# A hybrid Mamba, SSD and expert-FFN block on eight cores: ScalarE's list reordered, a third PSUM bank for expert units, three state products moved to VectorE

### Which function is being tuned?

```python
x = x + mamba(layernorm(x))
x = x + ffn(layernorm(x))
x = x + ssd(layernorm(x))
x = x + ffn(layernorm(x))

# mamba: 16 states for each of 256 channels
delta = softplus(dBC[..., :64] @ dt_proj_w.T + dt_proj_b)
deltaA = exp(delta[..., None] * A)                 # the decays
BX = (delta * xc)[..., None] * Bm[:, :, None, :]   # u * B, the injected term
hs = scan(deltaA, BX)                              # h = a h + b, along the tokens
y = einsum('blhn,bln->blh', hs, Cm) + D * xc
out = y * silu(z) @ out_proj_w.T

# ffn: every expert on every token, two of eight weighted
h = einsum('td,edf->etf', xf, expert_w) + expert_b[:, None, :]
combined = einsum('etf,te->tf', silu(h), full_w)
```

### What was edited?

ScalarE's list, GpSimd's and parts of TensorE's are put in another order. GpSimd makes the second half's u (`second_u`) after step 12 of the first half, where it made it after step 13, and takes `split.low(0)` in the second half. The expert units that run during the first FFN pair rotate over three banks (spare and the two front banks) where they had two (the front banks). Since the turned u of the second half lay in the spare bank, ScalarE now copies it once into an SBUF tile (`take_u(1)`) and scales it from there. Steps 12, 14 and 15 of the second half leave `BY_PE`: VectorE multiplies them, and TensorE and ScalarE no longer make them.

```diff
--- before.py
+++ after.py
@@ -456,7 +456,7 @@
         mm.then_inc(self.s_r, n)
 
     def bank_no(self, unit):
-        n = 2 if unit < self.n_few else len(self.h_banks)
+        n = 3 if unit < self.n_few else len(self.h_banks)
         return len(self.h_banks) - n + unit % n
 
     def h_bank(self, unit):
@@ -704,7 +704,7 @@
 
     HT, XC, CV, Z, DBC, DT, BT, UT, GT = range(9)
     WARM_UP = 12
-    BY_PE = (8, 10, 12, 13, 14, 15, NS + 3, NS + 5, NS + 7, NS + 9, NS + 11, NS + 12, NS + 13, NS + 14, NS + 15)
+    BY_PE = (8, 10, 12, 13, 14, 15, NS + 3, NS + 5, NS + 7, NS + 9, NS + 11, NS + 13)
     with ExitStack() as ctx:
         def sb(name, shape, dt=F32):
             return ctx.enter_context(nc.sbuf_tensor("m_" + name, shape, dt))
@@ -810,7 +810,7 @@
 
 
         ffn.use_banks(turn_bank, {i: mix_bank for i in range(NT - 1)}, mix_bank,
-                      [spare[:], Bps[:, 1].rearrange("p i t -> p (i t)"), front[0][:], front[1][:]])
+                      [Bps[:, 1].rearrange("p i t -> p (i t)"), spare[:], front[0][:], front[1][:]])
 
         xn = ffn.s[:, 0, 0:NT].rearrange("p (h t) d -> p h t d", h=2)
         block = ctx.enter_context(nc.Block())
@@ -823,7 +823,7 @@
         bias.whole = g[0:bias.E + 2]
 
 
-        u_turned = g[:].rearrange("p k t -> p (k t)")
+        u_turned = (g[:].rearrange("p k t -> p (k t)"), y2[:].rearrange("p k t -> p (k t)"))
         b_diag = hT[:].rearrange("p i (k t) -> p i k t", k=TB)
         scaled_u = [tile[:].rearrange("p k t -> p (k t)").rearrange("p (t d) -> p t d", t=TB) for tile in (sp_in, hT)]
         by_token = yps[:].rearrange("p k t -> p (k t)").rearrange("p (t d) -> p t d", t=TB)
@@ -836,7 +836,7 @@
 
         B_TURNED, U_TURNED, DIAGONAL = range(3)
         operands = [(B_TURNED, 0), (U_TURNED, 0), (DIAGONAL, 8), (DIAGONAL, 10), (DIAGONAL, 12), (DIAGONAL, 13), (DIAGONAL, 14),
-                    (B_TURNED, 1), (DIAGONAL, 15)] + [(DIAGONAL, step) for step in BY_PE if step >= NS]
+                    (B_TURNED, 1), (DIAGONAL, 15), (U_TURNED, 1)] + [(DIAGONAL, step) for step in BY_PE if step >= NS]
 
         def operand(kind, of):
             return operands.index((kind, of)) + 1
@@ -962,22 +962,23 @@
             bias.take_parts(pool)
             for n in range(NS):
                 read_out(0, n)
-                if n == NS - 3:
-                    second_u()
-                if n == 6:
+                if n == 7:
                     split.take_root(pool)
                 if n == 10:
                     split.bias_row(pool)
-                    split.low(pool, 0)
+                if n == NS - 4:
+                    second_u()
             for n in range(NS - 1):
                 read_out(1, n)
+                if n == 0:
+                    split.low(pool, 0)
                 if n == 2:
                     split.low(pool, 1)
-                if n == 4:
+                if n == 3:
                     ffn.scales(pool, 0)
                 if n == 5:
                     split.low(pool, 2)
-                if n == 6:
+                if n == 7:
                     split.low(pool, 3)
             ffn.diagonals(pool, 0)
             ffn.diagonals(pool, 1)
@@ -1113,7 +1114,7 @@
                 for t in range(TB):
                     for k in range(KD):
                         if h == 0:
-                            mm = nc.tensor.matmul(bank[:, k, t * P:(t + 1) * P], u_turned[:, t * D + k * P:t * D + (k + 1) * P],
+                            mm = nc.tensor.matmul(bank[:, k, t * P:(t + 1) * P], u_turned[0][:, t * D + k * P:t * D + (k + 1) * P],
                                                   b_diag[:, at % 2, t, :], start=(t == 0 and k == 0),
                                                   stop=(t == TB - 1 and k == KD - 1), skip_group_check=True)
                         else:
@@ -1220,8 +1221,8 @@
             broadcast_B(2)
             front_pieces = {0: lambda: second_conv(0, 2), 1: lambda: second_conv(2, 4), 2: lambda: (second_conv(4, 5), turn_u(0)),
                             3: lambda: (second_conv(5, 6), z_by_token(1, 0)), 4: lambda: second_conv(6, 7),
-                            5: lambda: (add_up(), second_conv(7, 8)), 6: lambda: z_by_token(1, 1),
-                            8: lambda: x_proj(1), 10: lambda: (accumulate_skip(0), turn_b(1), dt_proj(1)), 14: lambda: turn_u(1)}
+                            5: lambda: second_conv(7, 8), 6: lambda: z_by_token(1, 1), 7: lambda: add_up(),
+                            8: lambda: x_proj(1), 9: lambda: (turn_b(1), dt_proj(1)), 10: lambda: accumulate_skip(0), 14: lambda: turn_u(1)}
             for n in range(NS):
                 step_of_scan(0, n)
                 if n in front_pieces:
@@ -1249,13 +1250,12 @@
                 ffn.experts(pe, i, j)
 
             def fill():
-                keep_busy(nc, front[1][:, 0:P], ident, 3)
-
-            ffn_pieces = {1: lambda: turn_g(0), 3: lambda: out_proj(0), 4: lambda: (accumulate_skip(1), fill()), 6: lambda: fill(),
-                          5: lambda: (pe.wait_ge(split.s_step, 3), turn_pair(0)),
-                          7: lambda: (pe.wait_ge(bias.placed, 96), ffn.router(pe, 0, 2), experts(0, 0)),
-                          9: lambda: experts(0, 1), 11: lambda: experts(0, 2),
-                          12: lambda: experts(0, 3), 13: lambda: experts(1, 0)}
+                keep_busy(nc, spare[:, 0:P], ident, 4)
+
+            ffn_pieces = {1: lambda: turn_g(0), 2: lambda: out_proj(0), 3: lambda: fill(),
+                          4: lambda: (accumulate_skip(1), fill()), 5: lambda: (pe.wait_ge(split.s_step, 3), turn_pair(0)),
+                          6: lambda: fill(), 7: lambda: (pe.wait_ge(bias.placed, 96), ffn.router(pe, 0, 2), experts(0, 0)),
+                          9: lambda: experts(0, 1), 10: lambda: experts(0, 2), 12: lambda: experts(0, 3), 14: lambda: experts(1, 0)}
             for n in range(NS):
                 step_of_scan(1, n)
                 if n in ffn_pieces:
@@ -1345,9 +1345,9 @@
                 nc.scalar.activation(b_turned[:, h], bank_of(h, BT)[:, 0:TB * 2 * NS].rearrange("p (t n) -> p t n", t=TB),
                                      ACT.Copy).then_inc(s_inj, 1)
 
-            def take_u():
-                act.wait_ge(s_full, full(0, UT))
-                nc.scalar.activation(u_turned, bank_of(0, UT), ACT.Copy).then_inc(s_inj, 1)
+            def take_u(h):
+                act.wait_ge(s_full, full(h, UT))
+                nc.scalar.activation(u_turned[h], bank_of(h, UT), ACT.Copy).then_inc(s_inj, 1)
 
             def take_g(h):
                 act.wait_ge(s_full, full(h, GT))
@@ -1356,11 +1356,10 @@
             def scale_u(step):
 
                 n, at = step - NS, BY_PE.index(step)
-                act.wait_ge(s_full, full(1, UT))
-                act.wait_ge(s_inj, operand(B_TURNED, 1))
+                act.wait_ge(s_inj, operand(U_TURNED, 1))
                 act.wait_ge(s_B, BY_PE[at - 2] + 1)
                 for t in range(TB):
-                    ins = nc.scalar.activation(scaled_u[at % 2][:, t, :], bank_of(1, UT)[:, t * D:(t + 1) * D], ACT.Copy,
+                    ins = nc.scalar.activation(scaled_u[at % 2][:, t, :], u_turned[1][:, t * D:(t + 1) * D], ACT.Copy,
                                                scale=b_turned[:, 1, t, n:n + 1])
                 ins.then_inc(s_inj, 1)
 
@@ -1391,11 +1390,12 @@
             take_hT(1)
             act.wait_ge(s_a, 2)
             pieces = {0: lambda: split.square_ssd(act, 1), 1: lambda: split.square(act, 0), 2: lambda: split.square(act, 1),
-                      3: lambda: (split.square(act, 2), take_u(), diagonal(8)), 4: lambda: split.square(act, 3),
+                      3: lambda: (split.square(act, 2), take_u(0), diagonal(8)), 4: lambda: split.square(act, 3),
                       6: lambda: diagonal(10),
-                      7: lambda: (tables.load(tables.SILU), take_z(0), take_conv(1), take_z(1), tables.load(tables.EXP)),
-                      8: lambda: (diagonal(12), take_dlow(1)), 9: lambda: (diagonal(13), split.high(act, 0)),
-                      10: lambda: (diagonal(14), take_b(1)), 11: lambda: (diagonal(15), softplus(1))}
+                      7: lambda: (diagonal(12), tables.load(tables.SILU), take_z(0), take_conv(1), take_z(1),
+                                  tables.load(tables.EXP)),
+                      8: lambda: take_dlow(1), 9: lambda: diagonal(13), 10: lambda: (diagonal(14), take_b(1)),
+                      11: lambda: (diagonal(15), softplus(1), split.high(act, 0))}
             for n in range(LEAD):
                 decays(0, n)
                 if n == 1:
@@ -1406,17 +1406,18 @@
                     decays(0, n + LEAD)
                 if n in pieces:
                     pieces[n]()
-            pieces = {0: lambda: split.high(act, 1), 1: lambda: scale_u(NS + 5), 2: lambda: (take_g(0), split.high(act, 2), ssd.rates(act)),
-                      3: lambda: scale_u(NS + 7), 4: lambda: split.high(act, 3),
```

(22 more changed lines are left out.)

### Where does the old version spend its time?

The page is one execution under the profiler, slowest core; times in us unless marked ns, Lnnn a source line. Parts: engine busy times, 40 slices in busy tenths (PEclk is TensorE's granted clock), DMA queues, the critical chain, the costliest instruction groups (busy, mean ns, idle before and its releaser), DMA issues. The chain is left out here.

```text
span 216.8 us, 3979 instructions; the slowest of 8 cores (214.8 to 216.8 us)
## 1 busy us (share of the span) xinstructions
PE 184.7 (85%) x1377; PEld 140.2 (65%) x1377; DVE 158.7 (73%) x391; ACT 125.6 (58%) x256; POOL 102.2 (47%) x141
## 2 busy tenths in 40 slices
PE   6998798769696879499948997988997999997982
PEld 6785587758574756257645565747896998864641
DVE  2263999689788999647489796789999387377452
ACT  2277799999589999912332444668643324225240
POOL 7262577765978797644077352212399000102101
PEclk9999999999979988759999999999999999999999
DMA  6994996130421303000000000000022111000000
GB/s 132 283 302 156 283 234 187 26 97 6 96 55 45 97 0 97 2 3 0 0 2 3 0 0 0 2 3 0 6 22 24 18 23 17 3 0 2 3 24 24
DMA packets 14526, 12.34 MB, mean 57 GB/s; under 512 B 10406, under 2 KB 11818, under 8 KB 14506
## 3 DMA queue, kind: packets, MB, share of 16 engines
q1 hardware_dynamic: 14506, 12.08, 21.3%
HBM read 11.25 MB, written 0.29 MB: 53 GB/s over the span
## 5 line engine op out<-in xcount | busy, mean ns | idle before, releaser
L939 POOL TENSOR_TENSOR shared_region<-shared_region,m_c_sb 128x512 f32<-128x512 f32 x31 | 39.5, 1281 | 9.7 <-DVE shared_region L1534 9.7
L1339 ACT ACTIVATE shared_region<-m_delta,m_a_neg 128x256 f32<-128x256 f32 x64 | 28.4, 505 | 0.6 <-DVE m_delta L1506 0.6
L1133 PE MATMUL m_yps<-ident,shared_region 128*128 128x128 f32 x128 | 20.0, 287 | 0.1
L480 PE MATMUL m_front<-f_parts,f_zh 128*128 128x512 f16 x48 | 16.4, 428 | 3.1 <-ACT f_s L532 3.1
L1133 PEld LDWEIGHTS m_yps<-ident,shared_region 128*128 128x128 f32 x128 | 16.7, 151 | 3.1 <-issue 0.9
L1534 DVE TENSOR_TENSOR_SCAN shared_region<-shared_region,m_carry,m_Bps 128x256 f32<-128x256 f32 x22 | 15.3, 732 | 3.9 <-issue 3.5
L664 DVE SCALAR_TENSOR_TENSOR f_acc<-f_s,f_gate,f_acc 128x256 f32<-128x256 f32 x30 | 14.8, 492 | 2.5 <-ACT f_s L532 1.5
L532 ACT ACTIVATE f_s<-m_front,scale_back 128x512 f32<-128x512 f32 x12 | 8.1, 686 | 13.9 <-PE m_front L483 13.9
L1534 DVE TENSOR_TENSOR_SCAN shared_region<-shared_region,m_Bps 128x256 f32<-128x256 f32 x22 | 13.7, 669 | 0.5
L431 POOL TENSOR_TENSOR f_rr<-f_ss,f_half 128x1 f32<-128x1 f32 x6 | 3.6, 604 | 19.1 <-ACT f_sq L550 19.1
L2024 POOL TENSOR_TENSOR s_rr<-s_ms,shared_region 128x1 f32<-128x1 f32 x2 | 1.1, 540 | 24.0 <-DVE s_ms L2690 24.0
(11 more groups left out here) (437 smaller groups left out, 527.8 us busy)
## 6 DMA issues: line engine op xcount, KB each, us to landing
m_c_sb<-m_c_rows SPq DMA_DIRECT2D x8, 512.0 KB, 4.8
split_whole<-in_L_ffn_expert_w SPq DMA_DIRECT2D x4, 512.0 KB, 8.6
s_w_in<-in_L_attn_b_W_in SPq DMA_DIRECT2D x2, 656.0 KB, 9.6
m_w_conv<-in_L_attn_a_conv_w SPq DMA_DIRECT2D x2, 512.0 KB, 7.1
x_res<-in_L_attn_a_x SPq DMA_DIRECT2D x2, 256.0 KB, 5.4
m_w_in<-in_L_attn_a_in_proj_w SPq DMA_DIRECT2D x2, 256.0 KB, 7.6
s_w_out<-in_L_attn_b_W_out SPq DMA_DIRECT2D x1, 512.0 KB, 8.1
m_w_out<-in_L_attn_a_out_proj_w SPq DMA_DIRECT2D x1, 256.0 KB, 10.1
```

The source lines that it names most:

```text
L480: nc.tensor.matmul(hps, z_part[:, q, k, :], self.weights.parts[:, j, w_part, k, :], start=(k == 0 and z_part is self.zh and w_part == 0), ...
L939: nc.gpsimd.tensor_tensor(hc[:, step % NHC], hs[:, step % NHS], bc_mid(c_sb[:, quad % 2, n % NCQ, :], KD), ALU.mult).then_inc(s_hc, 1)
L1133: mm = nc.tensor.matmul(by_token[:, t, k * P:(k + 1) * P], hc[:, step % NHC, k, t * P:(t + 1) * P], ident[:], is_transpose=True, start=(n ...
L1339: ins = nc.scalar.activation(dA[:, step % NDA, m, :], delta[:, h, m, :], ACT.Exp, scale=a_neg[:, m, n:n + 1])
```

### How long did it take before?

| what | before |
| --- | --- |
| median of 3 runs | 220.22 us |
| the profiled execution's own time | 218.62 us |
| its span, slowest core (core 4) | 216.8 us |
| spans of all cores | 214.8 to 216.8 us |
| TensorE busy | 184.7 us (85%) |
| VectorE busy | 158.7 us (73%) |
| ScalarE busy | 125.6 us (58%) |
| GpSimd busy | 102.2 us (47%) |
| scans of the first half of the tokens | 24.6 to 58.0 us |
| scans of the second half | 59.9 to 99.6 us |

### What did the forecast say?

VectorE's scans were taken to set the pace: 5.2 us and about 1.1 us got back, less 2.1 us, gives 4.2 us, of which about 3.8 us stay after small losses; 216.4 us, range 213.8 to 219.4.

### Faster or slower?

Run time went up by 0.9%.

The changed kernel takes 222.06 us, the median of 10 executions (221.28 to 229.41), beside 219.42 us for the kernel before (10 executions, 218.65 to 225.07). The ratio is 1.009, with a 95% interval of 1.005 to 1.013: slower by 0.9%, where 216.4 us was forecast. The ratios here leave out executions in which one die ran slower and at a lower clock than the other, which the effect studied here can cause too, so the median of all executions stands beside each ratio.

The account below looks back on a forecast made before the run.

Parts of the forecast that it names:

- VectorE sets the pace of the second half: Second half: VectorE's scans follow one another from 60 to 99.6 us, and gate, output projection and FFN hang on the last.
- its late waits: End of the second half's scans: VectorE's waits for products (1.53, 1.96 us) and tanh (1.75 us) go, giving back 5.2 us.
- The wait for u of 1.1 us: At 59 us, ahead of the second half's scans: VectorE's wait for u, about 1.1 us, counted as got back.
- the 4.2 us of the forecast: End of the scan: 5.2 us and about 1.1 us got back, against 2.1 us for three more VectorE products.
- a little of it: Behind the scans, TensorE busy 8.5 of 10 us with expert units: with ScalarE's u copy, 4.2 us becomes about 3.8.
- only as a danger: Other steps: reordered pieces leave TensorE gaps and its clock falls; about 222 us, chance 0.07 for slower by over 0.5%.
- the copy of u, the weight splitting and the expert units: Slower case: ScalarE's copy of u and the late weight splitting hold up the expert units; about 222 us in all.
- only move: Slower case: the three added products (2.1 us) are paid while the waits merely shift elsewhere; about 222 us.

### Why was the prediction wrong?

The prediction said 216.4 us and faster with a chance of 0.83; the kernel measured 222.06 us against 219.42 us. Its steps, one by one.

**That VectorE sets the pace of the second half and that its late waits would go: right.** TensorE stood for 3.08 us in the kernel before because two banks held expert units that ScalarE had not yet taken, then ran at a granted clock of 0.67 between 90 and 100 us; VectorE waited 1.53, 1.96 and 1.75 us. After the change these waits are gone, and VectorE is busy 9.6 us of 10 there instead of 4.8. From the first scan of the second half to the last the stretch shrank from 39.7 us (59.91 to 99.63 us, the slowest core of before) to 37.1 us (59.09 to 96.17 us, core 3 of after). That is 2.6 us, against 3.1 us by the forecast's terms, 5.2 us given back less 2.1 us for three more products on VectorE. The added products took 0.67 to 0.68 us each, close to the 0.70 us that was forecast.

**The wait for u of 1.1 us counted as won: mis-sized, 0.1 us.** The forecast added the wait of VectorE for u ahead of the second half to the gain. From the step size to the first scan of the second half it took 4.5 us before (55.37 to 59.91 us) and 4.5 us after (54.62 to 59.09 us). VectorE's list changed too: the step size is now made one state earlier, so one more state of the first half stands behind it, and its scans fill the time in which u was waited for.

**The gain read from one core.** The waits were those of the slowest core of one execution. From step size to the end of the scans the eight cores of before took 42.7 to 44.3 us, those of after 41.5 to 41.6 us: a gain of 1.2 to 2.7 us depending on the core, not the 4.2 us of the forecast. With the first half's lists put back on all engines, the rest of the change took 218.48 us, a ratio of 0.995.

**Behind the scans "a little of it" let be lost: 0.5 us gained on most cores, about 1 us lost on some.** From the end of the scans to the second normalisation of the FFN it took 10.3 us on all cores before; after, 9.8 us on six cores and 11.1 to 11.2 us on two, whose clock was halved there. With the first half's lists put back three cores took 11.5 us; with the first half's lists alone changed all eight took 10.3 us. So this loss belongs to the second half's part: it leaves TensorE without work for 2 to 3 of the 10 us from 95 to 105 us, where it was busy all the time before, and on some cores the clock falls.

**The reordered first half given no term in the sum: this is the step that failed.** The forecast charged the new order only as a danger ("the reordered pieces leave TensorE with gaps at other steps, the clock falls there as it did here"), at about 222 us and with a chance of 0.07 for all that is slower. It named no step for such gaps, and the pieces that it named, the copy of u, the weight splitting and the expert units, are not those that did it. That this price of 222 us came out is luck: its waits in the second half did not "only move", they went. The gaps that cost most were in the first half, and could have been found by following one piece: the change moves the turning of B and the projection of the step size from behind the skip product of step 10 to step 9, where ScalarE has not yet written the tile `dlow` that they read. TensorE carries out its list in order, so it stops there for 1.5 us (less on cores that came late to it, down to 0.2 us), although the products of state 12 behind could run. It is the second stop within 6 us; 2.1 us are spent just ahead, waiting for the second half's convolution. On three of eight cores of the profiled execution the granted clock goes from full (2.4 GHz) to half at 45.3 to 46.1 us, before the second stop begins, and stays there for about 10 us. TensorE makes the projection and the products of states 12 and 13 in that time, and from about 50 us ScalarE and VectorE wait for it. Eight products took 2.07 us where a core at full clock took 1.16 us. The second half's step size came at 58.2 to 58.6 us on these cores, at 55.0 to 56.2 us on three whose clock was halved for about 3.4 us, and at 54.4 to 54.6 us on the two whose clock did not fall; the time is that of the slowest core: 219.7 us in the same execution in which another took 212.2 us.

**The main cause, measured.** With the turning of B and the step size's projection alone put back to their old place, and all else as changed, the kernel took 216.04 us, 0.985 (0.981 to 0.989) of the kernel before; moving these two pieces ahead costs 6.0 us and turns a gain of 1.5% into a loss of 0.9%. That 216.04 us lies near the forecast of 216.4 us is luck: the second half's part gave about 1 us of it (218.48 us with all of the first half as before), and some 2.4 us came from the rest of the first half's new order, to which the forecast gave nothing. That the clock carries it, and not the 1.5 us of waiting as such, is shown by filler: with 13 products of 128x128 that nobody reads put into both stops, where TensorE still waits 0.3 and 0.4 us and does no more useful work, it took 216.8 us and no core's clock fell between 42 and 57 us. With filler in the first stop alone it took 220.5 us (216.28 to 222.71), in the second alone 219.45 us: with either stop left the clock still falls on some cores.

**What stays open.** The first stop is there unchanged in the kernel with the two pieces put back, and halves the clock on six of eight cores, but for about 3.4 us only. What the moved pieces add is that it stays halved for about 10 us on some cores. It is not shown whether their wait does this or their products, of 32x32 and 64 rows, which come about 3 us behind the end of the first stop. Against the wait alone speaks a core that had it for only 0.32 us and yet ran 10.2 us at half speed; against the products alone speaks the kernel with both stops filled, which keeps them in their new place with the clock full on every core. A kernel that moves only these products and keeps a stop of 1.5 us was not run. The idea that the two stops must stand together was tried by putting the sum of squares back two steps, which shrinks the first stop to 0.22 us: the kernel still took 221.47 us, but it then waits 1.79 us at 37 us, so that the test is not a clean one. That the changed first half carries the loss without the second half's part was seen in the median (222.14 us with the first half's lists alone changed) and in the profile, where five cores had their step size at 58.1 to 59.9 us; the ratio, from three of ten executions, is 0.998. The slowest core of the changed kernel lost 7.5 us on the fastest: 4.0 us up to the step size, 1.4 us between the end of the scans and the second normalisation, and 2.1 us behind it (108.3 against 106.3 us to the end). The last part was not explained; the cores of the kernel before differ there too, from 106.2 to 107.7 us.

The Trainium skill, page "TensorE: Matmul & The Clock Gate", section on the HAM clock gate, says that the gate has two levels only, 1.2 and 2.4 GHz, and watches activity on a count that runs freely and does not start with the kernel. The trace of the changed kernel agrees with the first: stretches of 2 us read 1.00 or 0.50 with mixtures only at the edges. The second it does not show as such, but fits: cores 2 and 6, with TensorE busy the same 0.37 us in 42 to 44 us and 1.54 us in 44 to 46 us, part ways in the clock (1.00 against 0.88 in 44 to 46 us, 1.00 against 0.50 in 46 to 48 us).

### What carries over to other kernels?

When a piece is moved up in an in-order list, look for what its inputs wait for at the new place; an engine that stops there also holds back everything behind that was ready. For TensorE a stop can cost more than its length: here stops of 2.1 and 1.5 us were followed by up to 10 us at half clock just when the other engines waited for it, on some cores and not on others. On a metric of the slowest of eight cores such a risk is nearly a certainty: in all ten executions of the changed kernel some core took 219.2 us or more, while in nine of them another took 213.6 us or less. Compare the cores of one execution before trusting the profile of one, and test a suspected clock loss with filler in the stop, which costs a line or two and no useful work.

### What did the runs show of the hardware?

After a stop of TensorE of 2.1 us the granted clock was halved within 1.5 us of its end on four of eight cores, before any second stop. Where a second stop of 0.3 to 1.3 us and then products of 32x32 and 64 rows followed, it stayed halved for about 10.2 us on three of these four, although TensorE was busy without a break in the last seven to eight of them; on the fourth, with the same rows and 0.2 us of second stop, it was full again after about 3.4 us. Two other cores passed both stops, 2.1 and 1.5 us, at full clock. With the same first stop and full products of 128x128 ahead of the small ones (the turning of B put back) the clock was halved on six of eight cores, each for about 3.4 us, and the kernel took 216.04 us. In the kernel before, a stop of 1.77 us ahead of such full products left the clock at 1.00 from 42 to 56 us on the seven cores that had it.
